# Attention terms at the edges from one product of 24 columns, and work moved across the stage seams, in a graph kernel

### What does this kernel compute?

```python
# graph attention, per edge (idx_i, idx_j) and head
e = leaky_relu(alpha_src[idx_i] + alpha_dst[idx_j], 0.2)
ex = exp(e - segment_max(e, idx_i)[idx_i])
att = ex / segment_sum(ex, idx_i)[idx_i]
out = segment_sum(att[:, :, None] * Wh[idx_j], idx_i)
# second layer: the same with h = x @ W_gat, then
scores = layernorm(agg + b_gat).reshape(M, HEADS, NUM_EXPERTS).mean(1)
out = sum over the top 2 experts of w[e] * (gelu(x @ W1[e] + b1[e]) @ W2[e] + b2[e])
```

### What was edited?

In both graph stages the three matmuls of 8 columns per tile become one of 24 columns; VectorE adds the three parts with a reduction from PSUM to PSUM and waits for it before `products`. Around the stages: the first graph's list is read back during the sort instead of at the start of its stage; its accumulator is zeroed by ScalarE instead of VectorE; the values that the attention needs (`least_values`) are computed on VectorE before, not after, the wait for the gathered pairs of the second list; the second graph's list is read during the combining stage; the first expert unit is made ahead of the second graph's loop; and some mixing tiles of the sort go to other phases.

```diff
-MIXED_AFTER_PHASE = {5: 3, 6: 3, 7: 3, 8: 4, 9: 4}
+MIXED_AFTER_PHASE = {6: 3, 7: 3, 8: 4, 9: 4, 10: 3}
...
+            sp.wait_ge(key_values_ready, 4)
+            sp.wait_ge(list_saved, 16)
+            sp.dma_start(m.weights[:, 0:GNN.s * GNN.tp].bitcast(I32), m.sorted[GNN][:, 0:GNN.s * GNN.tp]).then_inc(list_back, 16)
             sp.wait_ge(ranked, 1)
...
+            def least_values():
+                dve.wait_ge(row_ready, NB)
+                dve.wait_ge(starts_in, 16)
+                dve.wait_ge(beyond_in, 16)
+                step(dve.tensor_reduce(m.narrow[:, :], m.beyond_row, AX.X, ALU.max))
+                step(dve.tensor_scalar(m.narrow[:, :], m.narrow[:, :], 0.0, None, ALU.is_equal))
+                least_v(dve, m, ps_s, least, v_ready, step, m.narrow[:, :])
...
+                least_values()
                 dve.wait_ge(pairs_in, 16 * TURNS)
...
-            if i == 0 and g is GNN:
-                step(dve.memset(m.acc[:, :], 0.0))
...
-            load(sp)
             either(m, sp, near["sp"], far["sp"])
...
# second graph: VectorE
+            eng.tensor_reduce(ps_e[o], ps_parts[o].rearrange("p t (c w) -> p t w c", c=3), AX.X, ALU.add).then_inc(terms_joined, 1)
             eng.wait_ge(gathered[u], arrivals * (16 * TG))
+            eng.wait_ge(terms_joined, k + 1)
             eng.tensor_tensor(z3[o], rows[u][:, :, g.acc + H:], ps_e[o], ALU.mult).then_inc(z_ready, 1)
...
-        for i, (a, b) in enumerate(parts):
-            eng.dma_start(index[:, a:b], m.sorted[g][:, a:b]).then_inc(list_in[i], 16)
...
+        for u in range(U):
+            x.make(eng, nc, 0, 0, 0, u)
         loop(eng, group)
...
# first graph: ScalarE, VectorE, TensorE
+        eng.activation(m.acc[:, :], m.ones[:, 0:1].broadcast_to([P, (NB + 1) * g.acc]), ACT.Copy, scale=0.0).then_inc(n("acc_zeroed"), 1)
...
             eng.wait_ge(terms_at_edges, k + 1)
+            eng.tensor_reduce(ps_e[o], ps_parts[o].rearrange("p t (c w) -> p t w c", c=3), AX.X, ALU.add).then_inc(terms_joined, 1)
...
+            eng.wait_ge(terms_joined, k + 1)
             eng.tensor_tensor(z3[o], rows[u][:, :, g.acc + H:], ps_e[o], ALU.mult).then_inc(z_ready, 1)
...
-                for c in range(3):
-                    last = nc.tensor.matmul(ps_e[o][:, t, :], one_hot_t[o][:, t, :],
-                                            m.terms[:, bass.ds(b, 1), c, :].rearrange("p o w -> p (o w)"),
-                                            start=c == 0, stop=c == 2)
+                last = nc.tensor.matmul(ps_parts[o][:, t, :], one_hot_t[o][:, t, :],
+                                        m.terms[:, bass.ds(b, 1), :, :].rearrange("p o c w -> p (o c w)"), start=True, stop=True)
...
# combining stage
+            sp.dma_start(ffn_list, m.sorted[FFN][:, 0:FFN.fits]).then_inc(ffn_list_in, 16)
```

More of the change, by code:

```diff
@@ L388, in sort_and_project @@
         "ranked", "ranked_saved", "paired", "pairs_in", "expanded", "expanded_turned"))
-    blocks_saved = sem("ffn_blocks_saved")
+    blocks_saved, list_back = sem("ffn_blocks_saved"), sem("gnn_list_back")
     list_ready, list_saved, words_saved, words_in = (sem(n) for n in ("list_ready", "list_saved", "words_saved", "words_in"))
@@ L469, in _ @@
             sp.dma_start(m.sorted[FFN], listed).then_inc(list_saved, 16)
+            sp.wait_ge(list_back, 16)
             sp.wait_ge(list_saved, 32)
@@ L881, in _ @@
                     list_pairs()
[L883 to L888, removed]
         @block.tensor
@@ L1008, in _ @@
             back(len(batches) - 1)
+            least_v_products(nc, pe, m, ps_s, least)
             pe.wait_ge(expanded, 1)
@@ L1012, in _ @@
             last.then_inc(expanded_turned, 1)
-            least_v_products(nc, pe, m, ps_s, least)
 def semaphores(g, sem):
@@ L1051, in decode @@
         for i, (a, b) in enumerate(parts):
-            dve.wait_ge(list_in[i], 16)
+            if g is FFN:
+                dve.wait_ge(list_in[i], 16)
             dve.tensor_scalar(index[:, a:b], raw[:, a:b], 8, None, ALU.arith_shift_right).then_inc(decoded, 1)
@@ L1067, in gnn_groups, with far_dve @@
     near, far = groups_near(nc, m, GNN, own, index, lane), groups_far(nc, m, GNN, own, index, lane)
+    def far_dve(dve):
+        dve.memset(m.acc[:, :], 0.0).then_inc(own("acc_zeroed"), 1)
+        dve.wait_ge(own("acc_zeroed"), 1)
+        far["dve"](dve)
     with nc.Block() as block:
@@ L1086, in _ @@
             decode(dve)
-            either(m, dve, near["dve"], far["dve"])
+            either(m, dve, near["dve"], far_dve)
         @block.tensor
@@ L1108, in __init__ @@
         self.w2 = w["w2"].rearrange("p (e c d) -> p e c d", e=NE, c=FC)
-        self.b1, self.b2, self.scratch = s["b1"], s["b2"], s["hidden0"]
+        self.b1, self.b2 = s["b1"], s["b2"]
+        self.listed, self.lane_room = self.list_room(m)
         self.hidden = [s[f"hidden{o}"].rearrange("p (c n) -> p c n", c=FC) for o in range(2)]
@@ L1116, in __init__, with list_room @@
         self.y_saved = [own(f"e_y_saved{o}") for o in range(2)]
+    @staticmethod
+    def list_room(m):
+        at = NE * Experts.FC + NE * D + 2 * Experts.FC * Experts.ST * P
+        assert 2 * FFN.fits <= 2 * Experts.ST * D
+        return m.slots[:, at:at + FFN.fits].bitcast(I32), m.slots[:, at + FFN.fits:at + 2 * FFN.fits]
     @staticmethod
@@ L1293, in ffn_near @@
     index, lane = lists["index"].bitcast(I32), lists["lane"].bitcast(BF16)
-    lane_room = x.scratch.bitcast(I32)[:, 0:g.fits]
+    lane_room = x.lane_room.bitcast(I32)
     parts = [(0, U * TG), (U * TG, g.fits)]
@@ L1306, in ffn_near @@
     lanes_of_block = m.four[:, 512:512 + P]
-    ps_e = [m.four[:, (2 + o) * 512:(2 + o) * 512 + TG * 2 * H].rearrange("p (t c) -> p t c", t=TG) for o in range(2)]
-    weight = [m.four[:, (2 + o) * 512 + 64:(2 + o) * 512 + 64 + TG * H].rearrange("p (t h) -> p t h", t=TG) for o in range(2)]
+    ps_parts = [m.four[:, (2 + o) * 512:(2 + o) * 512 + TG * 6 * H].rearrange("p (t w) -> p t w", t=TG) for o in range(2)]
+    ps_e = [m.four[:, (2 + o) * 512 + 128:(2 + o) * 512 + 128 + TG * 2 * H].rearrange("p (t c) -> p t c", t=TG) for o in range(2)]
+    weight = [m.four[:, (2 + o) * 512 + 192:(2 + o) * 512 + 192 + TG * H].rearrange("p (t h) -> p t h", t=TG) for o in range(2)]
     ps_sum = m.ps[0][:, 0:TG * g.acc].rearrange("p (t w) -> p t w", t=TG)
-    list_in, decoded, list_step = [n(f"list_in{i}") for i in range(2)], n("decoded"), n("list_step")
+    decoded = n("decoded")
     indexed, gathered = n("indexed"), [n(f"gathered{u}") for u in range(U)]
@@ L1316, in ffn_near @@
     weight_ready, messages_ready, summed, added = (n(a) for a in ("weight_ready", "messages_ready", "summed", "added"))
-    start_step = n("start_step")
+    start_step, terms_joined = n("start_step"), n("terms_joined")
     def loop(eng, group):
@@ L1386, in group @@
                 indices(i + 1, u)
-            if is_unit(i):
+            if is_unit(i) and (not isinstance(i, int) or i):
                 x.gelu(eng, i, q, q % 2, u)
@@ L1392, in act @@
             indices(0, u)
+        for u in range(U):
+            x.gelu(eng, 0, 0, 0, u)
         eng.wait_ge(decoded, 2)
@@ L1447, in dve @@
         for i, (a, b) in enumerate(parts):
-            eng.wait_ge(list_in[i], 16)
-            step(eng.tensor_scalar(lane_room[:, a:b], index[:, a:b], 255, None, ALU.bitwise_and))
-            eng.tensor_scalar(index[:, a:b], index[:, a:b], 8, None, ALU.arith_shift_right).then_inc(decoded, 1)
+            eng.tensor_scalar(index[:, a:b], x.listed[:, a:b], 8, None, ALU.arith_shift_right).then_inc(decoded, 1)
+            step(eng.tensor_scalar(lane_room[:, a:b], x.listed[:, a:b], 255, None, ALU.bitwise_and))
             step(eng.tensor_copy(lane[:, a:b], lane_room[:, a:b]))
@@ L1479, in terms @@
                 b = block_of(word, t)
-                for c in range(3):
-                    ins = nc.tensor.matmul(ps_e[o][:, t, :], one_hot_t[o][:, t, :],
-                                           m.terms[:, bass.ds(b, 1), c, :].rearrange("p o w -> p (o w)"),
-                                           start=c == 0, stop=c == 2)
+                ins = nc.tensor.matmul(ps_parts[o][:, t, :], one_hot_t[o][:, t, :],
+                                       m.terms[:, bass.ds(b, 1), :, :].rearrange("p o c w -> p (o c w)"), start=True, stop=True)
             ins.then_inc(terms_at_edges, 1)
@@ L1718, in dve @@
         messages(0, 0)
+        eng.wait_ge(n("acc_zeroed"), 1)
         loop(eng, group, peel_first=True)
@@ L2056, in combine @@
                + [("halves", NB * 6), ("den", NB * H), ("mean", NB), ("var", NB), ("room", NB), ("w_gat", 2 * K), ("att", 2 * K)])
+    ffn_list, _ = Experts.list_room(m)
+    assert sum(v.shape[1] for v in s.values()) <= NE * FC + NE * D + 2 * FC * Experts.ST * P
     w_gat, halves = s["w_gat"].rearrange("p (k n) -> p k n", k=2), s["halves"].rearrange("p (b n) -> p b n", b=NB)
@@ L2068, in combine @@
     in_first = 512 // K
```

(3 more changed lines are left out.)

### Where does the old version spend its time?

The page is one execution under the profiler, slowest core; times in us unless marked ns, Lnnn a source line. Parts: engine busy times, 40 slices in busy tenths (PEclk is TensorE's granted clock), DMA queues, the critical chain, the costliest instruction groups (busy, mean ns, idle before and its releaser), DMA issues. The chain is left out here.

```text
span 4110.7 us, 82686 instructions
## 1 busy us (share of the span) xinstructions
PE 3403.7 (83%) x20840; PEld 2619.6 (64%) x20841; DVE 2951.5 (72%) x6957; ACT 756.4 (18%) x2250; POOL 2145.5 (52%) x2264
## 2 busy tenths in 40 slices
PE   3988766728888888888888888875699999999985
PEld 2766555616666666666666666655476777777774
DVE  8988887867888878778888888866454445454547
ACT  5433311201111111111111111106111111111103
POOL 0000000026777777777777777750477777777770
PEclk7988878859999999999999999995799999999967
DMA  3111021137777777777777777781233333333328
GB/s 118 59 35 39 34 67 52 41 72 204 214 215 216 216 212 216 212 213 217 216 216 215 217 216 215 215 154 47 48 66 64 64 64 65 63 65 65 64 49 313
DMA packets 344116, 550.18 MB, mean 134 GB/s; under 512 B 73304, under 2 KB 243247, under 8 KB 343840
## 3 DMA queue, kind: packets, MB, share of 16 engines
q1 hardware_dynamic: 220994, 310.36, 25.3%
q0 software_dynamic: 94192, 208.34, 21.5%
q10 hardware_dynamic: 28782, 29.85, 2.6%
HBM read 492.68 MB, written 55.65 MB: 133 GB/s over the span
## 5 line engine op out<-in xcount | busy, mean ns | idle before, releaser
L1586 POOL DMA_INDIRECT slots<-gnn_table,slots x1391 | 1331.8, 957 | 566.9 <-issue 383.2
L1372 POOL DMA_INDIRECT slots<-ffn_table,slots x848 | 801.6, 945 | 439.3 <-issue 244.6
L1748 PE MATMUL bank<-slots 128*128 128x260 f32 x3424 | 903.4, 409 | 1.4 <-DVE slots L1681 1.4
L1748 PEld LDWEIGHTS bank<-slots 128*128 128x128 f32 x3424 | 647.4, 199 | 89.3 <-DVE slots L1681 1.9
L1730 PE MATMUL four_banks<-terms,slots 128*128 x5136 | 343.3, 170 | 282.4 <-DVE slots L1681 231.9
L1730 PEld LDWEIGHTS four_banks<-terms,slots 128*128 128x128 bf16 x5136 | 270.5, 97 | 474.7 <-issue 403.3
L1681 DVE TENSOR_TENSOR slots<-slots,four_banks 128x1040 f32<-128x1040 f32 x428 | 529.3, 1237 | 14.6
L1742 PE MATMUL four_banks<-weights 128*128 128x272 f32 x1926 | 504.6, 399 | 3.1 <-ACT slots L1638 2.0
L1689 DVE TENSOR_TENSOR acc<-acc,bank 128x260 f32 x856 | 361.8, 423 | 141.1 <-DVE acc L1689 100.5
L1742 PEld LDWEIGHTS four_banks<-weights 128*128 128x128 f32 x1926 | 373.4, 194 | 77.8 <-ACT slots L1638 3.1
L1649 DVE TENSOR_TENSOR slots<-four_banks,weights 128x512 f32<-128x512 f32 x428 | 294.4, 688 | 177.9 <-issue 177.9
(11 more groups left out here) (358 smaller groups left out, 4105.6 us busy)
## 6 DMA issues: line engine op xcount, KB each, us to landing
weights<-gnn_table SPq DMA_DIRECT2D x321, 408.0 KB, 3.6
slots<-gnn_lanes SPq DMA_DIRECT2D x428, 128.0 KB
slots<-ffn_lanes SPq DMA_DIRECT2D x212, 128.0 KB
expert_rows<-slots SPq DMA_DIRECT2D x48, 512.0 KB
slots<-gnn_table,slots POOLq DMA_INDIRECT x1391
wide<-expert_rows SPq DMA_DIRECT2D x8, 2048.0 KB, 14.3
slots<-ffn_table,slots POOLq DMA_INDIRECT x848
weights<-gnn_offsets SPq DMA_DIRECT2D x107, 96.0 KB, 3.7
```

The costliest lines, as they stand in the source:

```text
L1372: eng.indirect_dma_start(out=rows[u][:, t, :], out_offset=None, in_=m.table[g], in_offset=bass.IndirectOffsetOnAxis(ap=slot_index[u][:, t: ...
L1586: eng.indirect_dma_start(out=rows[u][:, t, :], out_offset=None, in_=m.table[g], in_offset=bass.IndirectOffsetOnAxis(ap=slot_index[u][:, t: ...
L1748: last = nc.tensor.matmul(ps_sum[u % 2][t // g.tp], one_hot[u][:, t, :], rows[u][:, t, 0:g.acc], start=t % g.tp == 0, stop=t % g.tp == g.t ...
```

### What were the times without the change?

| | before |
|---|---|
| median of 3 runs | 4108.65 us (4101.4 to 4114.51) |
| profiled execution: its time, its span | 4112.5 us, 4110.7 us |
| TensorE matmul busy | 3403.7 us (83%), 20840 instructions |
| TensorE weight load busy | 2619.6 us (64%) |
| VectorE busy | 2951.5 us (72%), 6957 instructions |
| GpSimd busy | 2145.5 us (52%) |
| ScalarE busy | 756.4 us (18%) |
| mean granted TensorE clock | 0.904 |

### What happened to the run time?

The edit cost 1.4% of the run time.

The changed kernel takes 4161.81 us (median of 6 runs, 4158.9 to 4163.77), against 4101.38 us before in the same comparison (6 runs): a ratio of 1.0141, 95% interval 1.0125 to 1.0157, so slower. TensorE lost 5,120 matmuls; VectorE gained 639 instructions, 640 reductions less the memset that went to ScalarE.

The account below looks back on a forecast made before the run. VectorE was taken to pace the first graph's stage and gathers nearly to fill the second's. Terms 103 - 35 - 22 - 4 gave +42 us, 4151 us, lowered to 4145 us for further shrinking waits; range 4075 to 4195 us.

Parts of the forecast that it names:

- VectorE paces the first graph's stage, TensorE does not: First graph's stage: VectorE sets the pace at 4.28 us a group; the matmuls removed come off TensorE, which has slack.
- The reduction costs 0.25 us and the wait behind it 0.03 us: First graph's stage, VectorE: these costs, less at most 0.11 us of vanishing TensorE waits, net 0.24 us a group, +103 us.
- The lighter TensorE returns 35 us in the second graph's stage: Second graph's stage: gathers wait 0.23 us a group for TensorE's sums; over 212 groups at most 48 us returns, taken as -35.
- The first seam returns 22 us and the second 4 us: Seams: values fit into VectorE's 13.22 us wait for gathered pairs and the 10.89 us memset leaves VectorE; -22 and -4 us.
- ScalarE's zeroing: First seam: zeroing on ScalarE holds back the first addition, so not all of the 10.89 us memset returns.
- The strongest way to the other side: First graph: reduction overlaps neighbours, TensorE waits vanish, +34 us; with -48 and -30, about 4065 us; chance of faster 0.24.
- The sum of +42 us: Whole kernel: 103 - 35 - 22 - 4 = +42 us, giving 4151 us, then forecast as 4145 us, slower.
- The further 6 us taken off the sum: Whole kernel: forecast set at 4145 us instead of 4151 us, as waits for TensorE may shrink more than counted.

### Why was the prediction right?

The cause of the slowdown is VectorE's new reduction in the first graph's stage. With it left out and the single matmul kept, the kernel took 4034.2 us instead of 4161.8 us; with three matmuls kept and the reduction alone added, 4172.3 us instead of 4071.1 us. So the reduction, with the wait behind it, costs 100 to 130 us, and merging the matmuls returns 10 us beside it and 37 us without it.

- **VectorE paces the first graph's stage, TensorE does not.** Right. The argument was that only 0.11 us a group of VectorE's idle time ended on TensorE, while TensorE waited 98.9 us in 800 for VectorE. After the change VectorE's waits for TensorE were gone from the same 800 us (3.1 us in the whole stage, 51.3 us before), and TensorE's wait for VectorE was 180.4 us. Busy shares alone would have misled: before the change TensorE was the busier engine, 698.5 us of 800 against VectorE's 646.6.
- **The reduction costs 0.25 us and the wait behind it 0.03 us; a little of the 0.11 us of waits for TensorE returns; 0.24 us net, +103 us over 428 groups.** Right in mechanism, and near in size because two errors offset each other. The reduction took 0.26 us, but the wait behind it 0.11 us, so the gross cost was 0.37 us and not 0.28. More came back than the 0.04 us that were counted: all of the 0.11 us of waits for TensorE, and 0.05 us that nobody had counted, because VectorE's one-hot comparisons fell from 407 to 360 ns. The net cost was 0.21 us a group in the traces, and 90.7 us for the kernel when the first graph's terms were put back. The Trainium skill, "VectorE: DVE Perf Modes", section "Rules for kernel authors", advises to minimize the number of VectorE operations and not of semaphores, and to expect a `tensor_reduce` on a hot path to be slow. That one more operation on VectorE costs time agrees with the 100 to 130 us here. The wait was not free either: the product started 0.11 us after the reduction's end, where before it had overlapped its predecessor by 0.08 us. Whether a `tensor_reduce` is slower than another operation of its size, no run here shows.
- **The lighter TensorE returns 35 us in the second graph's stage.** The forecast held, but this term was mis-sized most: the stage's stretch fell by 6.2 us in the traces, and putting back that stage's terms cost 9.6 us between medians. The error was to read all 35.2 us that GpSimd stood idle "until TensorE", in 800 us, as waiting. Counted in the timeline over the whole stage, that idle time has 55 gaps of 0.30 us, 16.6 us, which is the ordinary gap between any two gathers, and 13 long gaps of 25.7 us in all. After the change there are 51 short ones and 11 long ones of 20.1 us: only the long ones could shrink, and they shrank by 5.6 us. The gathers themselves, 590.7 us busy and 178.1 us between issues in 800, kept the pace. Where the long gaps come from was read in the traces and not tested. Of before, a line of the timeline of VectorE and one of GpSimd:

```profile
3177.51 0.35 DVE L1402 TENSOR_SCALAR slots<-slots 128x512 bf16<-128x512 bf16 x1 [5.21 <-issue]
```

```profile
3190.93 0.94 POOL L1372 DMA_INDIRECT slots<-ffn_table,slots  x1 [2.60 <-PE bank L1491]
```

  About every 82 us, which is one turn of the loop of 16 groups, VectorE stands 3.4 to 6.1 us with nothing that the profile shows to wait for. Six of the 13 long gaps come 6 to 13 us behind such a stop. After the change the stops are still there, at 3154.74 and 3235.38 us and so on. But a low TensorE clock goes with the gaps too: in the 8 us before each of the 13 long gaps ended, the mean granted TensorE clock was 0.67 to 0.84, against 0.97 from 3050 to 3850 us. Before the gap that ended at 3299.84 us, four matmuls of the experts took 3.76 us that had taken 1.96 us shortly before, and VectorE waited 4.09 us for TensorE's terms:

```profile
3283.95 1.96 PE L1141 MATMUL bank<-wide,weights 128*128 x4
...
3291.33 3.76 PE L1141 MATMUL four_banks<-wide,weights 128*128 x4
...
3298.22 0.19 DVE L1409 TENSOR_TENSOR slots<-slots,four_banks 128x32 f32<-128x32 f32 x1 [4.09 <-PE four_banks L1481]
...
3299.84 0.94 POOL L1372 DMA_INDIRECT slots<-ffn_table,slots  x1 [2.36 <-PE bank L1491]
```

  After the change ten of the 11 long gaps still follow such a stretch, at 0.60 to 0.79. So fewer matmuls did not keep the clock from falling there. What makes it fall, and whether it makes the gaps, was not tested.
- **The first seam returns 22 us and the second 4 us.** Right in size: the seams alone made the kernel 19.7 us faster between medians, and in the traces the first scaling came 26.2 us earlier and the second graph began 2.6 us sooner after the first. At the first seam this was in part luck. The values that moved into the wait returned their 11.5 us, and the steps from the list's first use to the first scaling became 11.7 us shorter without the 10.89 us memset. ScalarE's zeroing, which the prediction charged for, held back nothing: it ended at 893.90 us, and the first addition came at 902.80 us. Three shifts were not counted. The list was there earlier, so VectorE's wait before its first use fell from 11.49 to 4.35 us; the sort ended 3.6 us sooner; and the gathered pairs came 7.7 us later after the end of the sort. No run tried these parts one by one.
- **The strongest way to the other side, a net cost of 0.08 us a group and 4065 us.** It did not come: the reduction overlaps what stands before it but not what stands behind it, and the net cost was (1941.8 - 1853.4) / 427 = 0.21 us.
- **The sum of +42 us, and the forecast of 4145 us.** The time rose by 61.4 us against the 4100.42 us that twelve runs of the kernel before gave. By the kernels with parts put back, the first graph cost 90.7 us where 103 were counted, the second graph returned 9.6 us and not 35, and the seams 19.7 us and not 26. So the second graph's term was 25 us too hopeful and the seams 6 us, and the first graph's term, 12 us too heavy, hid part of that. The further 6 us taken off the sum, for waits that might shrink more, had no ground: even with those waits gone, the first graph's net cost stood near its estimate. The base of three runs, 4108.65 us, lay 8 us above the later one, which brought the forecast time closer to 4161.8 us than the forecast rise was to the measured one.

A lower TensorE clock could have been the cause instead. The mean granted clock from 1500 to 2300 us was 0.97 before, 0.94 with the change and 0.92 with the reduction left out as well; these are means of the two levels of 1.2 and 2.4 GHz. The Trainium skill, "TensorE: Matmul & The Clock Gate", Part 1, says that the clock falls to half when the engine has been idle; with the change the trace agrees, for TensorE's idle time before the terms' matmuls rose from 101.8 to 185.1 us. The sum of idle time does not explain every case: with the reduction left out it was 136.3 us, less than with the change, at a lower clock. What settles the matter is where VectorE waited. In the changed kernel it waited 3.1 us for TensorE in the whole stage, and 13.7 us for gathered rows against 10.4 us before, so a slower TensorE can hardly have lengthened it; and with TensorE's three matmuls and most of its clock given back, 0.96, the kernel took 4172.3 us and not less. The kernel with the lowest clock was the fastest, but there VectorE waited 27.0 us for TensorE in the stage, so some cost of the clock cannot be excluded in that one.

### What carries over to other kernels?

Work moved from one engine to another is priced on the receiving engine, with the wait behind it, in the stage where it lands. What it relieves is worth little more than the waits that ended on the relieved engine: here merging the matmuls alone returned 0.09 us a group, and the reduction that it required took 0.32 us. A sum that the matrix engine makes while it accumulates in PSUM should not go to the engine that sets the pace, even if that saves eight matmuls of twelve. And before idle time is counted as recoverable, subtract the gap that the engine has between any two of its instructions: 55 of the 68 waits counted here were just that gap.

### What did the runs show of the hardware that was not expected?

- A small operation that waits for a reduction from PSUM to PSUM started 0.11 us after its end (19.9 us over 178 groups), while the scaling, which waits for the maximum (128x16, written to PSUM), started 0.03 us after that one's end (6.1 us over 177). The reason of the difference was not looked for.
- One-hot comparisons of the same shape (128x512, bfloat16) on VectorE had a mean of 407 ns before and 360 ns after; 406 ns with the first graph's terms put back, 373 ns with three matmuls and the reduction, and 391 ns with one matmul and no reduction. The traces tell the long ones from the short ones by where in a gather of GpSimd they begin. In the kernel before, from 1500 to 2300 us, the 78 that took 0.40 us or more all began 0.49 to 0.65 us after the start of a gather, and ended 1.05 to 1.07 us after it; none of the 109 shorter ones began there. With the change 19 of 177 were long, 18 of them begun in that part of a gather. That the gather holds them up is read from this order and was not tried. An example of each from before:

```profile
1501.97 0.94 POOL L1586 DMA_INDIRECT slots<-gnn_table,slots  x1 [0.30 <-issue]
...
1502.48 0.54 DVE L1654 TENSOR_SCALAR slots<-slots 128x512 bf16<-128x512 bf16 x1
...
1505.73 0.95 POOL L1586 DMA_INDIRECT slots<-gnn_table,slots  x1 [0.30 <-issue]
...
1506.73 0.34 DVE L1654 TENSOR_SCALAR slots<-slots 128x512 bf16<-128x512 bf16 x1
```

- The nine gathers of sorted pairs at the first seam took longer to arrive once another transfer ran beside them: before, the first use came 2.1 us after the last gather's end (862.89 to 865.01 us); after, 9.7 us (859.40 to 869.11 us), with the store of the values into the table, now issued at 856.04 us, in flight. That store moves 0.30 MB in 6288 packets. That the one delays the other is read from the order of events and was not tried.
